# A new order of the first-stage turn, six pairs of row maxima in each, and query low rows 34 wide

## The edit

The first-stage loops of all four compute engines are reordered, and the last row tile is written out after the loop. Turns 5 to 14 hold six early pairs instead of four, turn 15 six instead of four, turn 16 two instead of four; per batch 70 pairs are early instead of 50, and the second stage has 442 pairs instead of 462. The ring of maxima has 8 buffers instead of 4. The low query rows are stored 34 wide instead of 64 wide, and each head is turned by itself, eight transposes for a pair of heads instead of four. Waits are added or moved to fit.

```diff
-S_RING, M_RING, PROBS_RING, MAX_RING, Q2_RING = 2, 3, 2, 4, 4
+S_RING, M_RING, PROBS_RING, MAX_RING, Q2_RING = 2, 3, 2, 8, 4
...
-EARLY_BY_TURN = {5 + 4 * c + pu: [max_block(pu, r, c) for r in range(RB)] for c in range(2) for pu in range(4)}
-EARLY_BY_TURN.update({13 + pu: [max_block(pu, r, 2) for r in range(RB)] for pu in range(2)})
-EARLY_BY_TURN.update({15: LAST_KEYS[13], 16: LAST_KEYS[14] + [max_block(2, r, 2) for r in range(2)], 17: LAST_KEYS[15]})
+EARLY_FROM, SLOTS = 5, 6
+WHOLE = [max_block(pu, r, c) for c, pus in ((0, 6), (1, 6), (2, 4)) for pu in range(pus) for r in range(RB)]
+EARLY_BY_TURN = {i: WHOLE[(i - EARLY_FROM) * SLOTS:(i - EARLY_FROM + 1) * SLOTS] for i in range(EARLY_FROM, 15)}
+EARLY_BY_TURN.update({15: LAST_KEYS[13] + WHOLE[60:62], 16: LAST_KEYS[14], 17: LAST_KEYS[15]})
...
-        qlow = sb("qlow", [P, TILES, H, HALF], BF16)
+        qrows = sb("qrows", [P, TILES, QROW], BF16)
+        qlow = qrows[:, :, 0:H * ROWS2].rearrange("p t (h s) -> p t h s", s=ROWS2)
... # GpSimd, one turn
                     if is_tile(i - 1):
                         scale_x1(i - 1)
+                    if is_tile(i):
+                        with_bias0(i)
+                    if is_tile(i - 1):
+                        values(i - 1)
                     if is_tile(i) and i < TILES - 1:
                         add_state(i)
                     if is_tile(i - 1):
-                        with_bias_o(i - 1)
-                    if is_tile(i):
-                        with_bias0(i)
-                    if is_tile(i - 1):
-                        values(i - 1)
+                        key_parts(i - 1)
+                        weigh_experts(i - 1)
                     if is_tile(i + 1):
                         two_heads(i + 1)
                     if is_tile(i - 1):
-                        key_parts(i - 1)
-                        weigh_experts(i - 1)
+                        with_bias_o(i - 1)
... # VectorE, one turn: the new order
+                for i in range(-2, TILES):
+                    residual_0(i - 1); normal_x(i + 1); early(i - 1, 5, sides=(0,)); normal_x1(i - 1)
+                    early(i - 1, 5, sides=(1,)); residual_1(i - 2); chunk_state(i); early(i, 0)
+                    with_biases(i - 1); best_two(i - 1); mask(i); which_two(i - 1); early(i, 1, sides=(0,))
+                    rest_part(i - 1); early(i, 1, sides=(1,)); middle_part(i - 1); low_part(i - 1)
+                    early(i, 2, sides=(0,)); gates(i - 1); phi_keys(i + 1); silu(i - 1); phi_queries(i + 1)
+                    statistics_x(i + 2); gate_sum(i - 1); early(i, 2, sides=(1,)); divide(i)
+                    early(i, 3, sides=(0,)); times_v(i - 1); early(i, 3, sides=(1,)); early(i, 4)
... # TensorE, one turn: the new order
+                for i in range(-2, TILES):
+                    chunk_state(i); project_hidden(i - 2); turn_x1(i - 1); turn_keys(i); turn_x(i + 1)
+                    early(i, 0); project_x1(i - 1); chunk_products(i); experts_u(i - 1); early(i, 1)
+                    project_kv(i + 1); early(i, 2); project_q(i + 1); chunk_output(i); add_tern(i)
+                    early(i, 3); to_tokens(i); experts_v(i - 1); query_rows(i - 1); turn_output(i)
+                    early(i, 4); turn_hidden(i - 1); project_output(i); early(i, 5); key_rows(i - 1)
... # shift_rows on TensorE
                     for r in range(RB):
-                        last = t.transpose(dst[:, r * P:(r + 1) * P],
-                                           qlow[:, qt * RB + r, 2 * jj:2 * jj + 2, :].rearrange("p h s -> p (h s)"), ident_b[:])
+                        for side in range(2):
+                            first = (2 * jj + side) * ROWS2
+                            last = t.transpose(dst[side * HALF:(side + 1) * HALF, r * P:(r + 1) * P],
+                                               qrows[:, qt * RB + r, first:first + HALF], ident_b[:])
```

More of the change, by code:

```diff
@@ L47 @@
 ROWS2 = SHIFT + 2
+QROW = H * ROWS2 + HALF - ROWS2
 KBLOCKS = S // 512
@@ L92, in early_banks @@
     a, f = i % 2, (i - 1) % 2
+    if i == TILES:
+        return (((0, 0), (1, 2)), ((0, 3), (1, 3)))[slot]
     if i == TILES + 1:
         return (((0, 3), (0, 1)), ((0, 0), (1, 3)))[slot]
-    return (((f, 3), (f, 0)), ((a, 3), (a, 0)), ((f, 3), (f, 0)), ((a, 3), (a, 0 if i == TILES else 1)))[slot]
+    return (((a, 0), (f, 2)), ((f, 3), (f, 0)), ((a, 2), (a, 3)), ((f, 0), (f, 1)), ((a, 3), (f, 3)), ((a, 1), (f, 0)))[slot]
 def early_after(e):
@@ L488, in weigh_experts @@
                     g.tensor_tensor(silu, silu, g1[j][:].unsqueeze(2).broadcast_to([P, E, R]), ALU.mult).then_inc(s["sg"], 1)
-                for i in range(-2, TILES + W):
+                for i in range(-2, TILES + 1):
                     if is_tile(i - 1):
                         scale_x1(i - 1)
-                    if is_tile(i) and i < TILES - 1:
-                        add_state(i)
-                    if is_tile(i - 1):
-                        with_bias_o(i - 1)
                     if is_tile(i):
@@ L500, in _ @@
                         values(i - 1)
+                    if is_tile(i) and i < TILES - 1:
+                        add_state(i)
+                    if is_tile(i - 1):
+                        key_parts(i - 1)
+                        weigh_experts(i - 1)
                     if is_tile(i + 1):
@@ L648, in turn_hidden @@
                     a.activation(sT[j], bk_(j, 0).rearrange("p (c q) -> p c q", q=P), ACT.Copy).then_inc(s["sT"], 1)
-                for i in range(-2, TILES + 1):
-                    if is_tile(i):
-                        turn_keys(i)
-                    if is_tile(i + 1):
-                        copy_x(i + 1)
+                for i in range(-2, TILES):
+                    if is_tile(i - 2):
+                        query_rows(i - 2)
                     if is_tile(i - 1):
@@ L657, in _ @@
                     if is_tile(i + 1):
-                        exp_queries(i + 1)
+                        copy_x(i + 1)
+                    if is_tile(i):
+                        turn_keys(i)
                     if is_tile(i - 1):
@@ L663, in _ @@
                     if is_tile(i - 1):
-                        high_copies(i - 1)
+                        middle_copies(i - 1)
+                        exp_gate(i - 1)
+                        query_lows(i - 1)
+                        tanh_u(i - 1)
+                    if is_tile(i + 1):
+                        exp_queries(i + 1)
                     if is_tile(i):
@@ L667, in _ @@
                     if is_tile(i - 1):
[L668 to L674, removed]
+                        high_copies(i - 1)
                     if is_tile(i):
                         turn_output(i)
-                    if is_tile(i - 1) and i < TILES:
-                        key_rows(i - 1)
                     if is_tile(i - 1):
                         turn_hidden(i - 1)
-                        query_rows(i - 1)
+                        key_rows(i - 1)
+                query_rows(TILES - 2)
+                copy_x1(TILES - 1)
+                high_part(TILES - 1)
+                high_copies(TILES - 1)
+                middle_copies(TILES - 1)
+                exp_gate(TILES - 1)
+                query_lows(TILES - 1)
+                tanh_u(TILES - 1)
+                key_rows(TILES - 1)
+                turn_hidden(TILES - 1)
+                query_rows(TILES - 1)
                 def shift_rows(pu):
@@ L850, in best_two, with which_two, rest_part @@
                     v.max(out=top8[j][:], in_=qkv[j][:, QKV1:QKV1 + E]).then_inc(s["topv"], 1)
+                def which_two(t):
+                    j, n = t % W, upto(b, t)
+                    dve.wait_ge(s["topv"], n)
+                    v.max_index(out=top8i[j][:], in_max=top8[j][:], in_values=qkv[j][:, QKV1:QKV1 + E]).then_inc(s["topi"], 1)
+                def rest_part(t):
+                    j, n = t % W, upto(b, t)
                     dve.wait_ge(s["part0"], n)
                     v.tensor_tensor(qkv[j][:, 0:NQK], qkv[j][:, 0:NQK], part[j][0], ALU.subtract).then_inc(s["rest"], 1)
-                    dve.wait_ge(s["topv"], n)
-                    v.max_index(out=top8i[j][:], in_max=top8[j][:], in_values=qkv[j][:, QKV1:QKV1 + E]).then_inc(s["topi"], 1)
                 def middle_part(t):
@@ L925, in row_maxima, with early @@
                     v.reduce_max(mmax[i][:], mx[i][:, :, :, 0:max_columns(pu)], AX_X).then_inc(s["mmax"], 1)
-                def early(i, slot):
+                def early(i, slot, sides=(0, 1)):
                     if has_early(i, slot):
                         entry, tile = early_entry(b, i, slot), EARLY_BY_TURN[i][slot]
-                        for side in range(2):
+                        for side in sides:
                             dve.wait_ge(s["early_ps"], entry + side + 1)
@@ L935, in early @@
                             row_maxima(tile[0], "early_read", entry + 2)
[L937 to L940, removed]
+                for i in range(-2, TILES):
```

(156 more changed lines are left out.)

17 lines of the change are left out of this document (8 added, 9 removed).

## The computation

```
xn = layernorm(x)
# layer 0: causal linear attention, 16 heads of 16, phi = elu + 1; ternary projection beside it
x = x + linear_attention(xn, W_qkv) @ W_out + (xn @ ternary(weight).T * alpha + bias)
xn = layernorm(x)
# layer 1: 16 query heads, 4 key/value heads, no mask; mixture of 8 experts (top 2, rank 64)
attn = softmax((xn Wq + bq) (xn Wk + bk)^T / 4)  @ (xn Wv + bv)  @ Wo + bo
moe  = sum over the top 2 experts of w_e * (silu(xn Wu_e) * (xn Wv_e)) @ Wo_e
x = x + attn + moe
```

## Where the time went without the edit

| | |
|---|---|
| time, median of 3 (lowest to highest) | 4132.55 us (4131.06 to 4132.68) |
| the profiled execution: its time, its span | 4131.19 us, 4129.5 us |
| busy: TensorE matmul, VectorE, ScalarE, GpSimd | 3939.3, 3458.9, 2714.4, 645.1 us |
| granted TensorE clock, mean | 0.992 |
| one first-stage turn with four early pairs (starts of `project_output`, L1156: 1189.49, 1210.24) | 20.75 us |
| one first-stage turn without early pairs (1131.46, 1149.49) | 18.03 us |

### One profiled run, no edit

One profiled execution on the slowest core, in us unless ns is written; L12 is line 12 of the kernel. 1 busy time (PEld: TensorE's weight loads), 2 busy tenths in 40 slices (PEclk: granted clock), 3 DMA queues, 4 the chain that ended last, 5 costly groups with the idle time before them and its releaser, 6 DMA issues.

```text
span 4129.5 us, 76887 instructions
## 1 busy us (share of the span) xinstructions
PE 3939.3 (95%) x30982; PEld 1580.9 (38%) x30982; DVE 3458.9 (84%) x6806; ACT 2714.4 (66%) x3650; POOL 645.1 (16%) x1309
## 2 busy tenths in 40 slices
PE   6999999999899999999989999999998999999999
PEld 4654222222565422222256632222226653222222
DVE  4888999996588899999658889999956888999994
ACT  3445777778444577777844467777784446777777
POOL 4442000000344100000034410000003441000000
PEclk9999999999999999999999999999999999999999
DMA  1000000000000000000000000000000000000000
GB/s 50 14 14 19 1 11 1 11 6 1 14 15 13 18 1 11 1 12 6 1 16 14 14 16 1 11 9 4 6 1 16 14 13 15 1 11 11 1 6 6
DMA packets 43409, 42.48 MB, mean 10 GB/s; under 512 B 8112, under 2 KB 42800, under 8 KB 43056
## 3 DMA queue, kind: packets, MB, share of 16 engines
q1 hardware_dynamic: 43056, 37.57, 2.9%
HBM read 20.78 MB, written 16.78 MB: 9 GB/s over the span
## 4 chain that ended last, share of the span: by engine, by line
PE 85%; DVE 8%; ACT 3%; POOL 2%; issue 2%; POOLq 0%; DVEq 0%; ACTq 0%
PE bank L1345 24%; PE bank L1246 15%; PE bank L1332 10%; PE bank L1335 10%; PE bank L1076 3%; PE bank L1181 3%; PE bank L1190 2%; ACT am L708 2%; DVE mx L917 2%; PE bank L1174 2%; DVE osb L838 2%; PE bank L1066 2%; PE bank L1112 2%; PE bank L1123 2%; PE bank L1127 2%
## 5 line engine op out<-in xcount | busy, mean ns | idle before, releaser
L917 DVE TENSOR_REDUCE mx<-bank 128x1 f32<-128x512 f32 (+2 forms) x4096 | 2550.0, 683 | 106.1 <-PE bank L1246 99.5
L708 ACT ACTIVATE am<-bank 128x1024 f32<-128x1024 f32 x2048 | 1984.8, 1021 | 590.6 <-PE bank L1335 586.1
L1345 PE MATMUL bank<-am,v 128*32 128x512 f32 x8192 | 1091.0, 605 | 2.6 <-ACT am L708 2.6
L1246 PE MATMUL bank<-k,q 64*128 64x512 bf16 (+2 forms) x4224 | 789.6, 380 | 40.0 <-DVE mx L917 22.8
L1332 PE MATMUL bank<-q,k 64*128 64x512 bf16 x4096 | 780.2, 378 | 6.3 <-ACT am L708 1.7
L1335 PE MATMUL bank<-q,k 34*128 34x512 bf16 x4096 | 779.0, 377 | 0.0
L1246 PEld LDWEIGHTS bank<-k,q 64*128 64x128 bf16 x4224 | 197.0, 93 | 1153.0 <-DVE mx L917 1065.4
L516 POOL TENSOR_TENSOR qlow<-mmax,minus_one 128x8 bf16<-128x8 f32 x128 | 29.4, 230 | 2441.0 <-DVE mmax L925 2441.0
L1332 PEld LDWEIGHTS bank<-q,k 64*128 64x128 bf16 x4096 | 201.7, 95 | 253.9 <-ACT am L708 110.1
L1335 PEld LDWEIGHTS bank<-q,k 34*128 34x128 bf16 x4096 | 200.2, 94 | 199.7
L1345 PEld LDWEIGHTS bank<-am,v 128*32 128x32 f32 x8192 | 161.2, 108 | 265.6 <-issue 258.9
(11 more groups left out here) (166 smaller groups left out, 3914.4 us busy)
## 6 DMA issues: line engine op xcount, KB each, us to landing
xin<-in_L_attn_x_dram SPq DMA_DIRECT2D x64, 128.0 KB, 2.0
xres_dram<-xn2T SPq DMA_DIRECT2D x64, 128.0 KB, 1.7
yt<-xres_dram SPq DMA_DIRECT2D x16, 512.0 KB, 3.8
out_dram<-yt SPq DMA_DIRECT2D x16, 512.0 KB, 2.9
wqkv<-in_L_attn_W_qkv_dram SPq DMA_DIRECT2D x1, 768.0 KB, 5.6
wu<-in_L_ffn_Wu_dram SPq DMA_DIRECT2D x2, 256.0 KB, 4.4
wve<-in_L_ffn_Wv_dram SPq DMA_DIRECT2D x2, 256.0 KB, 4.7
woe<-in_L_ffn_Wo_dram SPq DMA_DIRECT2D x1, 512.0 KB, 5.0
```

The costliest lines, as they stand in the source:

```text
L708: a.activation(probs[step % PROBS_RING][:, 2 * pair:2 * pair + 2, :], score_banks(entry), ACT.Exp, scale=HD ** -0.5).then_inc(s["s_read"], 1)
L917: v.reduce_max(mx[pu % MAX_RING][:, side, r:r + rows, column:column + 1] if rows == 1 else mx[pu % MAX_RING][:, side, r:r + rows, column], ...
L1246: last = mm(banks_of_sides[side][:, i * wide:(i + 1) * wide], q1[half, jj, at:at + P], k1[half, jj // 2, key:key + wide], start=True, stop ...
L1345: last = mm(banks[HB * h:HB * (h + 1), O_BANK, :], v1[:, kc, grp % KV, :], probs[step % PROBS_RING][:, h, :], start=kc == 0, stop=kc == KC ...
```

## Measured

The kernel now needs 1.1% less time.

| | before | after |
|---|---|---|
| time, median (lowest to highest) | 4131.81 us (4124.73 to 4132.68, 4 runs) | 4086.51 us (4085.5 to 4087.67, 4 runs) |
| the profiled execution: span | 4129.5 us | 4085.4 us |
| a first-stage turn with early pairs | 20.75 us (4 pairs) | 20.33 us (6 pairs) |
| a first-stage turn without early pairs | 18.03 us | 18.25 us |
| second stage, one batch | 670.9 to 671.7 us | 665.7 to 666.1 us |

The ratio is 0.9893, 95% interval 0.988 to 0.9905: 1.1% faster. The stages are read from the starts of the matmuls: a turn is the distance from one `project_output` to the next, a second stage runs from the first scores of a batch to the start of its last weighted sum. Of the 44.1 us between the two spans, 21.4 us lie in the four second stages and 22.7 us in what is ahead of them (8.7, 7.4, 3.0 and 3.6 us, batch by batch).

What follows compares the result with a forecast made beforehand. No single engine was idle much in first-stage turns, and TensorE set the second stage's pace; gains of 22 + 18 + 10 less 8 gave 42 us, so 4090 us was predicted, range 4045 to 4130.

Steps and rivals of the forecast that it cites:

- The turn: First-stage turn with early pairs: expected 20.3 us instead of 20.75, over 10 turns by 4 batches, 18 us gained.
- the collisions: First-stage turn: GpSimd additions overlapping two VectorE operations in the old order; 1.7 us of VectorE a turn come back.
- TensorE's gap of 1.2 us: First-stage turn of 20.75 us: about 1.2 us in which TensorE is not busy, expected to close in most part.
- The two long VectorE operations: First-stage turn: normalisation and subtraction beside GpSimd additions, 1.34 and 1.26 us, estimated at 0.41 and 0.48 us elsewhere.
- The feared other side: VectorE sets turns of 21.6 us and transposes run one after the other: about 4165 us; slower by over 0.2%, chance 0.12.
- The second stage: 20 pairs of maxima per batch leave it, saving TensorE 4.4 to 6.4 us per batch, about 22 us in all.
- its two sides of the move: Pairs moved between stages: about 22 us saved in the second; two more per first-stage turn cost TensorE 0.44 us.
- The other turns and the last tile: First-stage turns without maxima and the written-out last turn: some 10 us more gained.
- The shift's transposes: Second stage, 4 to 8 of half width: nothing if side by side, 0.4 us times 128 otherwise; 8 us counted lost.

## Review

### Why the prediction was right, and where its terms were off

**The main cause.** In the kernel before, GpSimd added 128x512 floats (`add_state`, 1.26 us) while VectorE ran the second layer normalisation's subtract-and-multiply, which then took 1.34 us instead of 0.41. TensorE needs the result for its next transposes, and waited for it: 1.18 us in each turn with early pairs. The kernel before with `add_state` alone moved behind `values` took 4089.43 us, ratio 0.99: about 41 us of gain from one call, while the whole change gained 45. The runs of the two overlap (4084.95 to 4092.32 us, and 4085.5 to 4087.67), so the whole change is not told apart from the one moved call. A useless addition put back in the old place took that version to 4140.4 us, and one put beside the same normalisation in the changed kernel took it from 4086.51 to 4131.25 us.

In the profiled execution with the one call moved (its fastest, a span 46.3 us shorter than before), 31 us lie in the turns with early pairs: 36 distances of 19.88 instead of 20.75 us, TensorE's wait being 0.25 instead of 1.18 us. Another 16 us lie in the second tile's turn of each batch, 17.09 instead of 21.0 to 21.1 us: there the wait fell from 2.53 to 1.59 us, and the granted clock, which had gone to 0.50 for about 7 us at the end of the longer wait, stayed at 1.00. That the shorter wait kept the clock up was not tested by itself, but with the useless addition put back the wait was 2.52 us and the turn 21.1 us in all four batches. In the turns without early pairs the normalisation took 1.35 us as well, but TensorE waited only 0.14 us for it, and one such turn gained only 0.17 us.

By the Trainium skill's page "SBUF — State Buffer", section "Who interferes with whom", VectorE in a two-port mode, which `tensor_scalar` can enter, and GpSimd take a shared port pair as an exclusive lock, and the one that starts later is blocked for the whole instruction. The order in the traces agrees: the normalisation began 0.07 us after the addition (1277.16 after 1277.09) and ended 0.15 us after the addition's end (1278.50 against 1278.35), and the same 0.15 us came back with the useless addition, whose data are others. But alone it takes 0.41 us, so not all of its work came after the addition; and no trace shows the mode or the lock itself.

**The turn.** The prediction had a turn with early pairs fall from 20.75 to 20.3 us, as the collisions go and TensorE's gap of 1.2 us closes; it is 20.33 us. It put VectorE at 18.7 us a turn; it is 18.6. The two long VectorE operations fell to the 0.41 and 0.48 us that it had estimated. It credited both as VectorE time; the runs show that only the first was on the path: with the one call moved the second took 1.43 us and the turn was 0.87 us shorter all the same. The gain was counted for ten turns in a batch, 18 us. There are nine distances of 20.33 us, 15 us in all, and the one into the first turn with six pairs grew from 19.25 to 20.01 us, so this term came to 12 us.

The feared other side, a turn set by VectorE at 21.6 us, did not come: TensorE is busy in all of 81.32 us of four turns. The prediction's 4165 us for that side does not follow from its own terms either: 34 us for the turns and 51 us for the transposes, less the 22 and 10 us gained elsewhere, give about 4185 us.

**The second stage.** 22 us were predicted for 20 pairs less in each of four stages, before the transposes. The pairs gave about 6.1 us a batch, 24 us (a second stage takes 672.0 us with the new order and four pairs a turn, against 665.9 with six). 0.8 us a batch is lost to the eight transposes of a shift, and 21.4 us are left; with the 8 us set aside for the transposes the prediction had 14.

**What moving the pairs is worth.** The sum took them as one of the larger gains, 22 us. The same pairs cost 0.46 us a turn on the other side, and with the new orders but four pairs a turn the kernel took 4092.24 us; so the move itself is worth about 6 of 45 us. The prediction had put 0.44 us a turn for it, so its two sides of the move hold; its weight was on the wrong part of the change, and it did not see that one moved call would do almost all.

**The other turns and the last tile.** The prediction had 10 us for both together, without saying how. From the last `project_output` to the first scores 23.1 us became 18.8 to 19.5, 16 us over four batches. With the old last turn and `add_state` moved it stayed at 22.8, so this comes with the rest of the change: the new order, and two pairs fewer in turn 16. Against that, the turns without early pairs went the other way, 18.03 to 18.25 us (with the one moved call they fell to 17.86), 3 us in all. The fill took 4 us more: 6 us up to the first `project_output` of a batch, less 2 us in the distance behind it, where TensorE waits 2.65 us for the normalisation and the granted clock is below 1.00 again. So about 10 us came out, but most of it from the end of the first stage, against losses that the prediction did not name.

**The shift's transposes.** 8 us were set aside for them. Alone in the kernel before, the 34-wide rows and eight transposes took 4136.09 us, ratio 1.0008 (0.9999 to 1.0018); by the trace they cost 3 us. The term was mis-sized: eight half-width transposes take 0.41 us where four took 0.40, so the two halves run side by side.

**How near the sum came.** 42 us were predicted and 45 measured. The mechanism of the turn was right and nearly to size, but the turns gave 6 us less than their term and the second stage, transposes included, 7 us more; that these two cancel is luck.

**Not settled.** With the new order, six pairs a turn are about 6 us faster than four. Six pairs in the old order with the one call moved were not tried, so no run shows whether the new order of VectorE and TensorE is needed for that. An equal delay of GpSimd's later calls without an addition beside the normalisation was not tried either.

### What to carry to other kernels

When an instruction takes three times as long in one place as an equal one elsewhere (1.34 against 0.41 us here), look in the timeline for what GpSimd did in that moment, before reordering anything: moving one call may be the whole gain. It pays only where something waits for the long instruction: here in the turns with early pairs and in the fill. Then ask which operation the moved one will meet next, and let it be one that nothing waits for. A queue's order also delays what stands behind the moved call: with GpSimd's whole new order alone, VectorE waited 1.31 us for a short factor, and the kernel took 4109.12 us, half of the gain gone.

### What the runs showed of the hardware

- **Full-width matmul groups take about 0.2 us longer behind groups of another tile shape.** From the chain of waits of the kernel before, and then of the changed one: `project_x1` (L1174, L1236) takes 1.32 us behind full-width matmuls and 1.51 us behind an early pair of 64 rows; `project_kv` (L1076, L1130) 1.72 and 1.91 us in the same way.

```profile
1280.12 1.09 PE bank L1066 x8
1281.21 1.32 PE bank L1174 x4
1282.53 1.72 PE bank L1076 x4
1284.25 0.54 PE bank L1246 x4
```

```profile
1242.01 0.32 PE bank L1316 x2
1242.33 1.51 PE bank L1236 x4
...
1246.84 0.32 PE bank L1316 x2
1247.16 1.91 PE bank L1130 x4
1249.07 0.32 PE bank L1316 x2
```

An early pair is 0.32 us of the chain when alone; two in a row are 0.54 us. So pairs spread over a turn cost more than pairs side by side. This fits that the turns of the new order with four pairs, where TensorE hardly waits, are no shorter (19.87 us) than those of the old order with the one call moved (19.88 us), where it waits 0.25 us; no run changed the spread alone. The difference of 0.19 us is as long as one weight load of 128x128 floats (0.19 us mean), so it could be the first load of a group, no longer hidden; this was only argued. By the Trainium skill's page "TensorE: Matmul & The Clock Gate", section "The mechanism", weight loads overlap running matmuls only when the row group differs, or when they go to the background weight buffer. Here full-width groups are the shorter ones behind full-width groups, where the row group is the same; the trace does not show which buffer a load goes to.
- **The granted clock in the fill goes with the wait ahead of it.** In the second tile's turn TensorE waits for the normalisation. At the end of waits of 2.5 to 2.7 us it fell to 0.50 (1.2 GHz) for 3 to 7 us in every batch of the kernel before and of the changed one; with GpSimd's new order alone the wait was 2.0 us, and it fell in two of the four batches; with `add_state` alone moved the wait was 1.59 us, and it stayed at 1.00 (2.4 GHz) in all four batches of the profiled execution. That turn took 21.0 to 21.1 us, 19.8 to 21.3, 17.5 to 20.7 and 17.09 us.
- **A subtraction of two SBUF tensors suffers too.** In the kernel before it took 1.26 us beside `two_heads` (1.04 us), with `add_state` moved 1.43 us beside that addition (1.26 us), and in the changed kernel 0.48 us with no addition beside it.
